# A four-layer graph and feed-forward kernel: edge marks from one key per edge, and a reordered first stage, seam, hops and router

**Profiler page.** The page is one execution under the profiler, slowest core; times in us unless marked ns, Lnnn a source line. Parts: engine busy times, 40 slices in busy tenths (PEclk is TensorE's granted clock), DMA queues, the critical chain, the costliest instruction groups (busy, mean ns, idle before and its releaser), DMA issues.

```text
span 1720.0 us, 30722 instructions
## 1 busy us (share of the span) xinstructions
PE 1515.6 (88%) x9054; PEld 813.7 (47%) x9054; DVE 918.1 (53%) x2102; ACT 632.5 (37%) x858; POOL 386.2 (22%) x355
## 2 busy tenths in 40 slices
PE   5788767799999998789999998999988925999996
PEld 4344334344445454344445444444544524766764
DVE  5766585857577886544142222223326665556542
ACT  3767763446444544222011221001122222555541
POOL 4446205400000110270260004400001111233222
PEclk9889878899999999899999998999999955999998
DMA  6000002000034332441310112321023433767853
GB/s 233 13 20 26 8 0 74 25 0 0 0 124 154 111 134 86 135 143 65 111 60 1 49 49 99 134 98 37 0 99 110 146 145 110 219 197 218 255 139 51
DMA packets 55685, 158.16 MB, mean 92 GB/s; under 512 B 6980, under 2 KB 8467, under 8 KB 55608
## 3 DMA queue, kind: packets, MB, share of 16 engines
q1 hardware_dynamic: 43704, 115.57, 18.9%
q0 software_dynamic: 11904, 41.62, 9.6%
HBM read 115.39 MB, written 41.78 MB: 91 GB/s over the span
## 4 chain that ended last, share of the span: by engine, by line
PE 47%; issue 26%; DVE 13%; ACT 6%; POOL 3%; DMA 2%; ACTq 1%; DVEq 1%; SPq 0%; POOLq 0%
PE ps L1159 12%; PE ps L1346 7%; PE ps L1330 6%; PE ps L1230 5%; PE ps L1075 2%; PE ps L1076 2%; PE ps L1077 2%; PE ps L996 2%; PE ps L556 2%; DVE hm L1790 2%; ACT th L1450 2%; DVE gn L1804 1%; PE ps L1318 1%; DVE bstat L512 1%; POOL wa L647 1%
## 5 line engine op out<-in xcount | busy, mean ns | idle before, releaser
L1159 PE MATMUL ps<-wa,tb 128*128 128x512 f16 x960 | 214.3, 384 | 6.9 <-DVEq L2083 5.2
L1230 PE MATMUL ps<-adj,nm 128*128 128x512 f16 (+1 forms) x960 | 178.5, 345 | 2.9 <-DVEq L2042 1.6
L1075 PE MATMUL ps<-gp,hop 128*128 (+1 forms) x400 | 154.4, 386 | 29.7 <-DVE hop L1795 18.6
L1076 PE MATMUL ps<-gp,hop 128*128 (+1 forms) x400 | 154.0, 385 | 0.0
L1077 PE MATMUL ps<-gp,hop 128*128 (+1 forms) x400 | 153.9, 385 | 0.0
L1159 PEld LDWEIGHTS ps<-wa,tb 128*128 (+1 forms) x960 | 93.8, 99 | 119.6 <-issue 10.9
L1230 PEld LDWEIGHTS ps<-adj,nm 128*128 x960 | 93.4, 97 | 88.4 <-issue 4.4
L1547 ACT ACTIVATE tb<-cx 128x512 f32 (+1 forms) x48 | 26.8, 559 | 282.5 <-DVE cx L2032 282.5
L1346 PE MATMUL ps<-wa,hT 128*105 128x512 f16 x576 | 126.8, 379 | 1.7 <-issue 1.7
L1159 PE MATMUL ps<-wb,hop 128*128 128x512 f16 x480 | 109.2, 389 | 0.0
L1159 PE MATMUL ps<-wa,hop 128*128 128x512 f16 x480 | 106.6, 383 | 2.9 <-DVEq L1969 2.9
(11 more groups left out here) (349 smaller groups left out, 2474.2 us busy)
## 6 DMA issues: line engine op xcount, KB each, us to landing
w_st<-in_ew SPq DMA_DIRECT2D x16, 2048.0 KB, 11.1
self_d<-cr SPq DMA_DIRECT2D x20, 512.0 KB, 2.9
cr<-self_d SPq DMA_DIRECT2D x20, 512.0 KB, 4.4
stage<-in_wn POOLq DMA_DIRECT2D x16, 512.0 KB, 3.9
x_d<-cr SPq DMA_DIRECT2D x10, 512.0 KB, 3.5
cx<-x_d SPq DMA_DIRECT2D x10, 512.0 KB, 4.1
cr<-x_d SPq DMA_DIRECT2D x10, 512.0 KB, 3.9
out<-cr SPq DMA_DIRECT2D x10, 512.0 KB, 2.7
```

Of the source, the lines that this page charges most:

```text
L1075: pe.matmul(acc, wh, gh, start=(s_ == 0), stop=False, skip_group_check=True)
L1076: pe.matmul(acc, wh, gl, start=False, stop=False, skip_group_check=True)
L1159: ins = pe.matmul(ps[:, b + c, :], lhs(part, k), w[:, w_, k, c * 512:(c + 1) * 512], start=(k == 0 and part == 0 and w_ == 0), stop=(last ...
L1230: ins = pe.matmul(ps[:, 6 + j, 0:w_], nm[:, part, s_, bass.ds(f * P, P)], adj[:, s_, CC * c:CC * c + w_], start=(s_ == 0 and part == 0), s ...
```

**Old kernel.**

- time, median of 3 runs: 1720.75 us (1716.56 to 1721.64)
- the profiled execution: 1721.65 us, span 1720.0 us, mean granted clock 0.94
- PE, PEld busy: 1515.6 us (88%), 813.7 us (47%)
- DVE busy: 918.1 us (53%)
- ACT, POOL busy: 632.5 us (37%), 386.2 us (22%)
- DMA: 158.16 MB, mean 92 GB/s

**Reference program.**

```python
x = x + L0_gnn(layernorm(x), src, dst)   # x1 = h @ W1 + b1 (512 wide); deg by segment_sum; then four hops:
                                         #   alpha = tanh(x_i @ Wi + x_j @ Wj + bg[k])
                                         #   gnn += segment_sum(dis[row] * dis[col] * alpha * x_j, col)
                                         #   out = concat([x1, gnn])
x = x + L0_ffn(layernorm(x))             # x @ W.T, plus one of four low-rank parts by top-1 gate
x = x + L1_gnn(layernorm(x), src, dst)   # two layers h @ W_self + mean_of_neighbours @ W_neigh + b
x = x + L1_ffn(layernorm(x))             # router softmax, top 313 tokens of each of 8 experts, w1, gelu, w2
```

**Modification.** It replaces the code that GpSimd made for each window and chunk by one number for each edge, `key`, made once by VectorE, with which the index row plus the window's base is compared; a window's first visit covers six chunks instead of four and each further visit two instead of four, ScalarE's share of source marks is confined to the first four chunks, and the closing product of zeros is dropped (the first visit's last chunk closes the sum). The 25 windows are spread over the ten tiles (two behind each of the first five, three behind each of the others). The high part of a tile is made by ScalarE straight from `xt`, the normed tile in 32 bits by GpSimd, and the low part by VectorE instead of GpSimd. W1 is loaded into four buffers. Degrees are taken in two parts, the inverse square root by VectorE's own steps instead of ScalarE's Sqrt, the first features by GpSimd (high) and VectorE (low); the first half hop is unrolled and stands ahead of them, and ScalarE's tanh is called once at the start. The reciprocal of `dinv_row` is cut in four. The conversion of `ffnW` goes by one pair of slices for each hop. In the router's norm GpSimd makes `cy`, ScalarE the high part directly. Memory is laid out anew (left out below).

```diff
-GC = 4
+GC, GV = 6, 2
+GA = 4
...
-BATCHES = ((0, 2), (2, 6), (6, 10))
+BATCHES = ((0, 2), (2, 4), (4, 7), (7, 10))
...
+WINDOWS = tuple(range(2 * t, 2 * t + 2) if t < 5 else range(3 * t - 5, 3 * t - 2) for t in range(NT))
...
-    tr_n(0, 0), ln_n(0, 1), work(last, 1)
-    stats_n(1), tr_n(0, 1), ln_n(1, 0), done_n()
-    for step, lag in steps:
-        if lag == 1:
-            step(last, 1)
+    tr_n(0, 0), ln_n(0, 1), work(last, 1), done_n()
+    ends = [step for step, lag in steps if lag == 1]
+    for step in ends[:-1]:
+        step(last, 1)
+    tr_n(0, 1)
+    for step in ends[-1:]:
+        step(last, 1)
+    stats_n(1), ln_n(1, 0)
...
-                step.link(v.tensor_tensor(z2, z, z, ALU.mult))
-                step.link(v.tensor_tensor(z2, z2, ve, ALU.mult))
+                if single:
+                    step.link(v.scalar_tensor_tensor(z2, z, ve, z, ALU.mult, ALU.mult))
...
-                ln_low(g, A, 0, t, y, yh[:, t % 2, :], yl[:, t % 2, :])
+            def ln_a(t):
+                j = t % 2
+                g.wait_ge(A.aff, 1 + sum(t >= t1 for _, t1 in BATCHES))
+                if t >= 2:
+                    g.wait_ge(A.lo, t - 1)
+                g.tensor_scalar(y[:, j, :], xt[:, t, :], lnv_a[:, 1, t:t + 1], lnv_a[:, 2, t:t + 1],
+                                ALU.mult, ALU.add).then_inc(A.y, 1)
...
-            def codes(w):
...
-                j = w % 2
-                if w >= 2:
-                    g.wait_ge(s_win, w - 1)
-                link(g.tensor_scalar(ctmp[:, j, :], dst_f[:], winneg[0:EP, w:w + 1], -1.0, ALU.add, ALU.max))
-                link(g.tensor_scalar(ctmp[:, j, :], ctmp[:, j, :], float(WIN), None, ALU.min))
-                g.tensor_tensor(code[:, j, 0:NCH], ctmp[:, j, :], shw[:], ALU.add).then_inc(s_code, 1)
...
-            g.wait_ge(s_shw, 1)
-            codes(0), codes(1), ln_low_a(0), ln_low_a(1)
+            def first_features(t0, t1):
+                for t in range(t0, t1):
+                    g.tensor_scalar(gp2[:, 0, t, :], gn[:, t, :], dis16[:, t:t + 1], None, ALU.mult).then_inc(s_ghi, 1)
...
+            ln_a(0), ln_a(1)
             for t in range(NT):
                 if t + 2 < NT:
-                    ln_low_a(t + 2)
-                codes(2 * t + 2), add_x(t), codes(2 * t + 3)
-            for w in range(2 * NT + 2, NWIN):
-                codes(w)
+                    ln_a(t + 2)
+                if t == 8:
...
+            g.wait_ge(s_dis, 4)
+            g.wait_ge(A.mm, NT)
+            first_features(5, NT)
...
+                if isinstance(r, int):
+                    g.wait_ge(s_hlo, NT * (2 * HOPS - 1) + 2)
+                else:
+                    g.wait_ge(s_abc, r + 2)
+                    g.sem_inc(s_tick, 1)
...
             g.wait_ge(s_hlo, 2 * NT + 2)
-            whole(a["ffnW"], wa, s_wf)
...
+                    g.wait_ge(D_.aff, D_.r + 2 * r + j + 1)
+                    g.sem_inc(s_tick, 1)
+                    g.wait_ge(D_.lo, D_.m + 2 * r + j)
+                    g.sem_inc(s_tick, 1)
+                    g.tensor_scalar(cy[:, 0, :], cr[:, j, :], lnv[:, 1, j:j + 1], lnv[:, 2, j:j + 1],
+                                    ALU.mult, ALU.add).then_inc(D_.y, 1)
+                    g.wait_ge(D_.y, D_.n + 2 * r + j + 1)
+                    g.sem_inc(s_tick, 1)
                     ln_low(g, D_, r, j, cy, dyh[:, j, 0, :], dyh[:, j, 1, :])
...
                     pe.reg_add(count, count, 1)
...
-                    turn_a(t + 1)
-                products(t), window(2 * t), window(2 * t + 1)
...
+            turn_a(0)
+            for t in range(NT):
+                products(t)
+                if t == 7:
+                    degrees(0, 5, ps[:, 4, 200:210])
+                for w in WINDOWS[t]:
+                    if w == NWIN - 1:
+                        pe.wait_ge(s_abc, 1)
+                        broadcast_a((0, 1, 3))
+                        degrees(5, 8, ps[:, 2, :])
+                    window(w)
+                    if w == WINDOWS[t][0] and t + 1 < NT:
+                        turn_a(t + 1)
+            degrees(8, NT, ps[:, 2, :]), row_degrees()
             pe.wait_ge(s_arow, 1)
-            pe.wait_ge(s_dis0, 1)
-            pe.wait_ge(s_degi, 1)
...
             def ln(t):
-                j = t % 2
                 s.wait_ge(A.aff, 1 + sum(t >= t1 for _, t1 in BATCHES))
-                s.activation(y[:, j, :], xt[:, t, :], ACT.Identity, scale=lnv_a[:, 1, t:t + 1],
-                             bias=lnv_a[:, 2, t:t + 1]).then_inc(A.y, 1)
-                s.wait_ge(A.y, t + 1)
-                s.activation(yh[:, j, :], y[:, j, :], ACT.Copy).then_inc(A.hi, 1)
+                s.activation(yh[:, t % 2, :], xt[:, t, :], ACT.Identity, scale=lnv_a[:, 1, t:t + 1],
+                             bias=lnv_a[:, 2, t:t + 1]).then_inc(A.hi, 1)
...
-                    for c in range(GC - 1):
-                        ins = s.activation(to[:, c, :], iota128[:], ACT.Abs, scale=-1.0, bias=at[:, c:c + 1])
-                    return ins
...
-                if w >= 1:
-                    s.wait_ge(s_ohs, w)
-                distances(first, dist[:, 0]).then_inc(s_dist, 1)
+                first = s.value_load(lohi[0:1, 0, w:w + 1], min_val=0, max_val=NCH - GC - GV)
+                at = slo[:, bass.ds(first, GA)]
...
+                    ins = s.activation(dist[:, j, c, :], iota128[:], ACT.Abs, scale=-1.0, bias=at[:, c:c + 1])
...
                 s.wait_ge(s_dist, w + 1)
...
-            first_features(0)
-            s.wait_ge(s_abc, 1)
-            hop_half(0, 0), first_features(1)
             with s.Fori(0, HOPS - 1) as k:
...
+                s.activation(dyh[:, j, 0, :], cr[:, j, :], ACT.Identity, scale=lnv[:, 1, j:j + 1],
+                             bias=lnv[:, 2, j:j + 1]).then_inc(D_.hi, 1)
...
             def first_high():
                 s.wait_ge(s_wld[0], 16)
                 s.activation(w1b[:, 0, 0, :], w_st0[:], ACT.Copy, scale=SW).then_inc(s_whi, 1)
...
                 v.tensor_tensor(cand[:, 0:NWIN], wtmp[:, 1, 0], wtmp[:, 1, 1], ALU.min)
                 v.tensor_tensor(cand[:, 64:64 + NWIN], wtmp[:, 0, 0], wtmp[:, 0, 1], ALU.min).then_inc(s_cand, 1)
...
+                link(v.tensor_scalar(shi_i[:], src_i[:], 7, None, ALU.logical_shift_right))
+                v.tensor_scalar(rest[:], dst_f[:], 1.0 / WIN, 0.004, ALU.mult, ALU.add)
+                link(v.tensor_copy(shi[:], shi_i[:]))
+                v.scalar_tensor_tensor(slo[:, 0:NCH], shi[:], -float(TP), src_f[:], ALU.mult, ALU.add)
+                link(v.tensor_copy(q_i[:], rest[:]))
+                link(v.tensor_copy(q_f[:], q_i[:]))
+                link(v.scalar_tensor_tensor(rest[:], q_f[:], -float(WIN), dst_f[:], ALU.mult, ALU.add))
+                link(v.tensor_scalar(below[:], rest[:], 0.0, None, ALU.is_lt))
+                v.scalar_tensor_tensor(q_f[:], below[:], -1.0, q_f[:], ALU.mult, ALU.add)
+                link(v.scalar_tensor_tensor(rest[:], below[:], float(WIN), rest[:], ALU.mult, ALU.add))
+                link(v.tensor_scalar(rest[:], rest[:], 1.0, None, ALU.add))
...
+            def low_a(t):
+                v.wait_ge(A.y, t + 1)
+                ln_low(v, A, 0, t, y, yh[:, t % 2, :], yl[:, t % 2, :])
...
+                def marks(chunk, n, n_s, dst, src):
+                    at, lo = key[:, bass.ds(chunk, n)], slo[:, bass.ds(chunk, n)]
+                    for c in range(n):
+                        v.tensor_scalar(dst[:, c], iotaw[:], winbase[0:EP, w:w + 1], at[:, c:c + 1], ALU.add, ALU.is_equal)
+                    for c in range(n_s, n):
+                        ins = v.tensor_scalar(src[:, c], iota128[:], lo[:, c:c + 1], None, ALU.is_equal)
+                    return ins
...
                 if w >= 2:
-                    v.wait_ge(s_gfree, w - 1)
-                visit(first, oh_d[:, j], oh_s[:, j]).then_inc(s_ohd, 1)
+                    v.wait_ge(s_win, w - 1)
+                marks(first, GC, GA, oh_d[:, j], oh_s[:, j]).then_inc(s_ohd, 1)
...
+                    marks(chunk, GV, 0, tile_of(ohv_d, n % 2), tile_of(ohv_s[:], n % 2)).then_inc(s_xd, 1)
...
+            def take_degrees(n, t0, t1, at):
+                v.wait_ge(s_dct, n)
+                link(v.tensor_scalar(dtmp[:, 0, t0:t1], at[:, t0:t1], 1.0, None, ALU.max))
...
+            def source_scale(t0, t1):
...
+            def first_features(t0, t1):
+                for t in range(t0, t1):
+                    v.wait_ge(s_ghi, t + 1)
+                    ins = v.scalar_tensor_tensor(gp2[:, 1, t, :], gn[:, t, :], dis16[:, t:t + 1], gp2[:, 0, t, :],
+                                                 ALU.mult, ALU.subtract)
+                ins.then_inc(s_gp, 1)
...
+            edges(), stats(0, 2), coefficients(0), ranges()
             for c in range(4):
                 w1_low(c)
-            split_v1(), ranges()
+            split_v1(), low_a(0), turned(0), stats(2, 4), coefficients(1), low_a(1), one_hots(0), one_hots(1)
```

(147 more changed lines are left out.)

356 lines of the change are left out of this document (175 added, 181 removed).

**Estimate beforehand.** It took TensorE as nearly full in the first stage, with VectorE, then waiting for GpSimd's codes, becoming the limit. Savings of 12 + 18 + 7 + 5 = 42 us off 1720.75 us gave 1679 us, range 1650 to 1704.

**Outcome.** The edit saved 3.7% of the run time.

The changed kernel takes 1656.43 us (median of four runs, 1654.19 to 1658.0), beside 1719.78 us for the kernel before on the same chip: a ratio of 0.9633, with a 95% interval of 0.9614 to 0.9652, or 63 us less. The profiled execution has a span of 1652.6 us where the one before had 1720.0; it is the fastest run of after beside the slowest of before, so the two traces differ by 67 us.

What follows compares the result with a forecast made beforehand.

Steps and rivals of the forecast that it cites:

- The first stage: Products and windows: about 37 us of VectorE's wait for GpSimd's codes removed, 25 us of work added, 12 us saved.
- the prices: First-stage work added to VectorE: 128-wide marks 0.25 us each, low parts about 0.9 us each, scales and features about 5 us.
- slow case: Two-operation marks take half as long again, VectorE gains some 40 us, seam's gain lost: near 1728 us; slower chance 0.04.
- The seam: Last window to hops: first half hop no longer waits for degrees, square root, features; repeated table loads go; 18 us saved.
- The reciprocal: Between two half hops: 8.16 us cut to its first tenth there, the rest falling into the hops' slack; 7 us saved.
- The conversion: Weight conversion spread over the hops instead of bunched in one; may give 5 us.
- The router: Router's stage: counted as nothing, since TensorE fills it.

**Why the prediction came out right in its sum's direction and too small.**

The prediction said 1679 us, 1650 to 1704; the kernel took 1656.4. It was right that the time falls and in most of the places where it falls; it summed 42 us where 63 came. One term was far too small, two places were left out, and the terms whose size came out near did so partly by luck.

**The main cause.** VectorE is on the path from the first stage to the end of the first hop, and the change takes away what held VectorE up there: waits for GpSimd, GpSimd's work beside VectorE's, and a long reciprocal. With the conversion of the second layer's weights put back into one go the kernel took 15.5 us more (1671.95); with the reciprocal put back whole between the two halves of the first hop 12.6 us more (1668.99); with both 27.2 us more (1683.66), and the first hop was back at 91.6 us of the 93.9 before the change, where it is 71.9 after. With the first stage's low parts given back to GpSimd, beside the normed tiles that it now makes, it took 18.8 us more (1675.18), and with the scales and features put back ahead of the first half hop 8.7 us more (1665.1). The parts overlap and are not to be added up beyond the two that were tried together. GpSimd's codes for the marks were not put back: that their end shortened the first stage is read from the two traces alone.

**The first stage: 12 us forecast, 12.5 in the trace, partly by luck.** The prediction set the wait for GpSimd's codes (29.2 of 111 us) against the work that VectorE takes on, and let VectorE become the limit. Scaled to 147 us the wait is 38.7 us and not about 37, so its own terms give nearly 14. From the first window's last product to the last window's, first before, then after:

```profile
50.40:203.40 153.00, 122.30 (x803) 61.58 (x802) 104.50 (x304) 110.39 (x243) 77.95 (x87) 0.90 0.05 19
46.70:190.90 144.20, 116.88 (x801) 58.61 (x800) 127.69 (x391) 74.65 (x159) 30.13 (x22) 0.92 0.05 20
```

VectorE (the third engine) stood idle 48.5 us before and 16.5 after, so 32.0 us of waiting went, and it worked 23.2 us more: 8.8 us remain. The other 3.7 us were there when the first window ended (46.7 us, before at 50.4), which the prediction did not count. In five kernels of the experiments whose first stage is that of the changed kernel the last window came at 192.0 to 195.7 us, so 12.5 is the upper end of 7.7 to 12.5. VectorE is the limit in places: busy 34.35 of 35 us from 65 on, 42.00 of 50 from 100 on. The direction and the cause were right, the exact agreement is luck. ScalarE lost more than a quarter of its marks (156 before, 100 after), which enters no term.

Two of the prices were off with little harm to the sum: a low part takes 1.21 us, not 0.9, and a mark with two operations is dearer than one with one. Where GpSimd is idle, four marks of the kernel before take 1.13 us, 0.28 each:

```profile
110.94 1.13 DVE L1731 TENSOR_SCALAR oh_d<-iotaw,code 125x500 f16<-125x500 f16 x4
```

and six of after 1.99 us, 0.33 each. The prediction's slow case had asked for half as long again, and by its own terms it would have ended near 1737 us (1679 + 40 + 18), not 1728. The following lines are of one timeline, that of the changed kernel:

```profile
65.75 0.41 DVE L1784 TENSOR_SCALAR ohv_s<-iota,slo 125x128 f16 x2
...
66.85 1.27 POOL L705 TENSOR_TENSOR xt<-xt,gn 128x512 f32<-128x512 f32 x1 [14.35 <-DVE gn L1756]
...
67.28 3.30 DVE L1782 TENSOR_SCALAR wa<-iotaw,winbase,key 125x500 f16<-125x500 f16 x6
68.10 1.38 POOL L700 TENSOR_SCALAR y<-xt,lnv_a 128x1024 f32<-128x1024 f32 x1
...
72.92 1.99 DVE L1782 TENSOR_SCALAR wa<-iotaw,winbase,key 125x500 f16<-125x500 f16 x6
```

Six marks beside GpSimd take 3.30 us, 1.31 us more than six without it. Two of GpSimd's instructions overlap them: the last 0.8 us of an addition of two tensors, and a multiplication of one tensor, 1.38 us. What each costs shows where it stands alone beside the marks. The first two lines are of the kernel before, the last two of the changed kernel:

```profile
92.19 2.14 DVE L1731 TENSOR_SCALAR oh_d<-iotaw,code 125x500 f16<-125x500 f16 x4
92.30 1.36 POOL L665 TENSOR_TENSOR xt<-xt,gn 128x512 f32<-128x512 f32 x1 [6.37 <-DVE gn L1705]
...
149.22 8.15 POOL L709 TENSOR_SCALAR gp<-gn,dis 128x512 f16<-128x512 f32 x5 [3.81 <-DVEq L1842]
150.57 3.04 DVE L1782 TENSOR_SCALAR wa<-iotaw,winbase,key 125x500 f16<-125x500 f16 x6 [1.51 <-issue]
```

The addition of 1.36 us cost the four marks 1.01 us; the multiplications that ran beside the six marks for all of their 3.04 us cost them 1.05 us, a third. So what GpSimd does beside the marks is paid by VectorE for the most part where GpSimd reads two tensors, and for about a third where it reads one. The Trainium skill says in "SBUF — State Buffer", section "SBUF: two separate sides", that one port pair is shared by VectorE and GpSimd, and that it is "an exclusive lock, not a bandwidth split", held for a whole instruction by whichever came first, where VectorE's operation is in a two-port mode or has two inputs in SBUF. The lines with the addition come near to that (1.01 of 1.36 us); those with the multiplications do not (1.05 of 3.04 us), and there the measurement decides. Which mode the marks ran in no line here shows.

The prediction took the mean of one mark, 0.39 to 0.48 us, as its price. That mean holds GpSimd's share, and it also counts twice where one mark begins before the one ahead ends: the four marks above that take 1.13 us have a mean of 0.35 us.

**The seam: 18 us forecast, 13.7 in the trace** from the last window to the first hop product. With scales and features put back ahead of the half hop, that distance went from 11.8 to 22.7 us, so 10.9 us are the order; about 3 are left, which agrees with the 1.28 us table loads, one a round before, that the unrolled half hop no longer has. The forecast was too high because it took nearly all of TensorE's idle time between 200 and 230 us. It also took the table load at 218.31 us for the first of the half hop; that one stands at 212.29 us, so the wait ahead of the half hop was some 6 us shorter than it read. And a part of the 13.7 us only moves: from the last window to the chain of the first hop, seam and reciprocal together gave 17.3 us (65.2 before, 47.9 after) where 18 + 7 = 25 were forecast.

**The reciprocal: 7 us forecast, 12.6 measured**, of which 9.1 us are found in the trace of the run that put it back. The step was right: the first hop's chain started 7.2 us later, TensorE waiting 9.3 us instead of 1.9 for the last weights of that half hop. What the term left out came behind it: after that wait the chain's 80 small products took 5.1 us instead of 3.1, with the granted clock at 0.51 of full speed from 248 to 252 us where the changed kernel has 1.00 during the same products. That the rest of the reciprocal falls into the hops' slack was right: the second hop takes 71.8 us without the small reciprocals and 71.7 with them.

**The conversion: 5 us forecast, 15.5 measured.** This is the step that failed most, the term put as what spreading it "may give", without a price for GpSimd's work beside VectorE's. Before the change VectorE's 40 products and low parts of the first hop took 44.7 us beside the conversion, and 34.2 after. The stretch became a wait and the wait a lower clock: with the conversion alone put back into one go these 40 took 49.1 us, TensorE waited 15.2 us for evictions instead of 0.7, and took 2.9 us longer over the same 410 products, at a mean granted clock of 0.90 instead of 1.00. Together that is nearly the 17.5 us by which the first hop grew in that trace (89.4 instead of 71.9 us).

**The router: nothing forecast, 4.9 us in the trace** from the third layer's means to the first comparison. That TensorE fills that stage was true of its middle only: at its end TensorE waited 13.6 us for GpSimd's low parts before the change and 10.0 after. It was not tried by itself, and which of its edits gained it stays open.

**The second layer: not in the sum at all, 7 us net in the trace.** The change acts here too, on the order of the loads and on the layer's end, though the text on the profile before names only the first stage, the hops and the router. A wait of TensorE of 8.66 us for the tile before last is gone, with the order of loads the likely cause; that was not tried alone. The new order at the layer's end, which the prediction passed over, costs: with the old order put back the kernel took 6.9 us less, 1649.54 us.

**What to carry to other kernels.**

Price an instruction of VectorE from the length of a run of them in a stretch of the timeline in which GpSimd is idle, and then add what GpSimd costs wherever the two run side by side: in these traces most of the length of GpSimd's operations on two tensors (1.01 of 1.36 us) and about a third of those on one (1.05 of 3.04 us), beside marks that read one tensor. On a path that VectorE sets, work given to GpSimd is not free, and taking it back to VectorE can pay although VectorE is the busier engine. When an engine's long instruction or stretched work lies ahead of a stage, count what waits behind it, not its own length alone: the evictions that TensorE waits for, and the lower clock that its products were seen to run at behind such a wait. And a reordering at the seam of two layers is to be judged by the distance between two points that it cannot move, one on either side: a wait that vanishes may stand again, longer, a few instructions on.

**What the runs showed of the hardware that I had not expected.**

- GpSimd's 2.16 us subtraction and the 1.26 us addition behind it made two 128-wide marks of VectorE, 0.41 us together otherwise, last 3.35 us; two 128x640 products lasted 4.32 us instead of 1.56 beside the last 1.0 us of a cast and a 2.48 us subtraction. Where GpSimd reads two tensors VectorE lost most of the overlap, with one tensor input and with two; GpSimd's multiplications of one tensor cost VectorE's marks a third of it (1.05 of 3.04 us).
- A mark that adds one scalar and compares with another takes 0.33 us where one that only compares takes 0.28 (125x500, 16 bits, GpSimd idle).
- In the first hop the granted clock had a mean of 0.88 with TensorE busy 78.92 of 93.9 us, and of 1.00 with 71.23 of 71.9, so idle time there cost more than itself: the same 410 products took 7.7 us more of busy time. In the kernel before TensorE stood idle from 317 to 328 us, and its clock was granted at 0.50, the lower of its two levels (1.2 of 2.4 GHz), from 324 to 332 us and at 1.00 from there on.
